# The causal mask added by VectorE instead of TensorE, and two copies a step moved to ScalarE

**Profiler page.** How to read it: one execution, slowest core, us unless ns; L and a number is a source line. 1 busy time by engine, 2 the same in 40 slices (tenths; PEclk the granted TensorE clock), 3 DMA queues, 4 the chain that set the end, 5 groups by cost and what they waited for, 6 DMA issues and landing times.

```text
span 2343.5 us, 40002 instructions; the slowest of 8 cores (2332.8 to 2343.5 us)
## 1 busy us (share of the span) xinstructions
PE 2254.6 (96%) x15040; PEld 1367.3 (58%) x15040; DVE 958.7 (41%) x2066; ACT 625.2 (27%) x1014; POOL 237.9 (10%) x448
## 2 busy tenths in 40 slices
PE   4999999999999999999999879999999899999996
PEld 2888888865666666666666544444444644444443
DVE  0000000007767767777677733222225523333334
ACT  0000000006666666666656630000002400000003
POOL 1000000000100000000000101111110111111110
PEclk8999999999999999999999999999999999999998
DMA  9999999423233222332222219777764455555557
GB/s 159 168 170 171 171 170 169 85 27 48 37 47 45 37 37 37 44 49 37 37 37 37 37 34 196 117 117 116 117 117 56 64 83 81 81 79 82 87 86 290
DMA packets 78088, 214.49 MB, mean 92 GB/s; under 512 B 8784, under 2 KB 11984, under 8 KB 71376
## 3 DMA queue, kind: packets, MB, share of 16 engines
q0 software_dynamic: 63936, 174.19, 49.4%
q1 hardware_dynamic: 13968, 37.76, 5.2%
HBM read 369.30 MB, written 16.78 MB: 165 GB/s over the span
## 4 chain that ended last, share of the span: by engine, by line
PE 94%; DMA 3%; DVE 1%; issue 1%; ACT 1%; another core or an unknown queue 0%; POOL 0%; DVEq 0%; ACTq 0%; POOLq 0%
PE P L387 37%; PE P L350 19%; PE P L332 9%; PE P L335 9%; PE P L460 6%; PE P L481 5%; PE P L500 5%; DMA arena<-xs 2%; PE P L505 1%; PE P L438 1%; DMA arena<-wo 1%; PE P L396 1%; PE P L423 1%; DVE arena L742 0%
## 5 line engine op out<-in xcount | busy, mean ns | idle before, releaser
L387 PE MATMUL P<-arena 128*128 128x512 bf16 x4096 | 908.3, 380 | 11.8 <-DMA arena<-wo 7.6
L387 PEld LDWEIGHTS P<-arena 128*128 128x128 bf16 x4096 | 400.1, 98 | 491.4 <-issue 22.3
L350 PE MATMUL P<-arena 128*128 128x512 bf16 x2048 | 499.9, 379 | 0.7 <-DVE arena L692 0.7
L612 ACT ACTIVATE arena<-arena 128x256 bf16<-128x256 f32 (+7 forms) x256 | 321.6, 1256 | 244.6 <-PE P L460 134.9
L350 PEld LDWEIGHTS P<-arena 128*128 128x128 bf16 x2048 | 200.4, 98 | 204.5 <-issue 0.9
L799 DVE TENSOR_TENSOR arena<-P,arena 128x512 f32<-128x512 f32 x128 | 88.4, 691 | 522.9 <-PE P L396 274.7
L332 PE MATMUL P<-arena 128*128 128x256 bf16 x1984 | 224.1, 274 | 7.4 <-DMA arena<-xs 7.4
L460 PEld LDWEIGHTS P<-arena 128*128 128x128 bf16 x2304 | 157.3, 98 | 117.9 <-issue 46.0
L335 PE MATMUL P<-arena 128*128 128x256 bf16 x1984 | 221.7, 272 | 0.0
L692 DVE CAST arena<-P 128x256 bf16<-128x256 f32 x64 | 27.2, 425 | 464.2 <-PE P L335 416.9
L332 PEld LDWEIGHTS P<-arena 128*128 128x128 bf16 x1984 | 194.9, 98 | 31.7 <-issue 7.6
(11 more groups left out here) (54 smaller groups left out, 1182.5 us busy)
## 6 DMA issues: line engine op xcount, KB each, us to landing
arena<-xs POOLq DMA_DIRECT2D x31, 2048.0 KB, 44.5
arena<-wq POOLq DMA_DIRECT2D x128, 256.0 KB, 7.9
arena<-wt POOLq DMA_DIRECT2D x128, 256.0 KB, 4.4
arena<-wo POOLq DMA_DIRECT2D x120, 256.0 KB, 4.0
arena<-xo SPq DMA_DIRECT2D x64, 256.0 KB, 6.7
out<-arena SPq DMA_DIRECT2D x16, 1024.0 KB, 8.8
arena<-wkv POOLq DMA_DIRECT2D x4, 1024.0 KB, 22.9
arena<-xs POOLq DMA_DIRECT2D x4, 512.0 KB, 25.2
```

The lines of the kernel that those rows point to most:

```text
L350: mm = t.matmul(out, wq[h % 2][:, kc * 128:(kc + 1) * 128], xm[:, 2 * hf:2 * hf + 2, kc, :], start=(kc == 0), stop=(kc == DC - 1))
L387: mm = t.matmul(bank[j], ctx[:, kc, i * 128:(i + 1) * 128], w, start=(kc == 0), stop=last)
L612: sc.activation(dst[:, 0:n], src[:, 0:n], AF.Exp, bias=mx[:, col:col + 1], scale=-1.0, accum_out=ls[:, col:col + 1]).then_inc(S["a_exp"], 1)
```

**Starting point.**

- time, median of 3: 2347.57 us
- lowest and highest of the 3: 2347.02, 2411.8 us
- time of the profiled execution: 2345.38 us
- span of its slowest core (core 3): 2343.5 us
- spans of the eight cores: 2332.8 to 2343.5 us
- TensorE busy: 2254.6 us, 96%
- VectorE busy: 958.7 us, 41%
- ScalarE busy: 625.2 us, 27%
- chain that ended last, by engine: PE 94%, DMA 3%

**Task.**

```python
q = jnp.dot(x, Wq).reshape(b, t, H, HD).transpose(0, 2, 1, 3)      # H = 32, HD = 128
kv = jnp.dot(x, Wkv).reshape(b, t, G, 2, HD)...                    # G = 8 groups, 4 heads each
scores = jnp.einsum('bhqd,bhkd->bhqk', q, k)
scores = jnp.where(causal[None, None], -jnp.inf, scores)
weights = jax.nn.softmax(scores * (1.0 / HD ** 0.5), axis=-1)
ctx = jnp.einsum('bhqk,bhkd->bhqd', weights, v)
x = _layernorm(x + jnp.dot(ctx, Wo) + bo)
x = _layernorm(x + (x @ W.T + bias + lora_out))
```

**Change tried.** The mask matmul is gone. VectorE adds the mask to the last 256 columns of the piece in PSUM (`masked`), then does one other operation, then the pass over the piece (`shifted`), which waits for the addition. Copies 3 and 5 of turned P go to ScalarE, after its second and its third exponential; VectorE keeps copy 4. The order of VectorE's normalisations and reciprocals in a step is shifted so that one stands between each addition and its pass. The waits of the transposes and of the products with V follow.

```diff
--- before.py
+++ after.py
@@ -178,7 +178,7 @@
             + [f"xr{i}" for i in range(QTS)]
             + ["t_kv", "t_q", "t_s", "t_p", "t_pv", "t_g", "t_w", "t_t", "t_h",
                "a_kv", "a_q", "a_exp", "a_p", "a_ctx", "a_h", "a_sd", "a_y", "a_t",
-               "v_ini", "v_kv", "v_s", "v_l", "v_p", "v_pt", "v_n", "v_x", "v_r", "v_bn", "v_mv", "v_rs", "v_nm", "v_y", "v_t"]
+               "v_ini", "v_kv", "v_m", "v_s", "v_l", "v_p", "v_pt", "v_n", "v_x", "v_r", "v_bn", "v_mv", "v_rs", "v_nm", "v_y", "v_t"]
         )
         S = {n: es.enter_context(nc.semaphore(n)) for n in names}
 
@@ -449,13 +449,13 @@
             def turned(d, g):
                 cls, k0, nk = groups(d)[g]
                 p = p_small[cls // 2] if cls % 2 == 0 else p_big[cls // 2]
+                if d == 0 and g == 0:
+                    t.wait_ge(S["mask"], 16)
                 t.wait_ge(S["v_p"], 4 * d + cls + 1)
-                if g == 0 and d >= 1:
-                    t.wait_ge(S["v_pt"], 3 * d)
-                elif 1 <= g <= 3:
-                    t.wait_ge(S["a_p"], 3 * d + g)
-                elif g >= 4:
-                    t.wait_ge(S["v_pt"], 3 * d + g - 3)
+                if g == 5:
+                    t.wait_ge(S["v_pt"], d + 1)
+                elif g >= 1 or d >= 1:
+                    t.wait_ge(S["a_p"], 5 * d + g)
                 for k in range(nk):
                     mm = t.transpose(TURN[:, k * 128:(k + 1) * 128], p[:, (k0 + k) * 128:(k0 + k + 1) * 128],
                                      mask[:, 256:384])
@@ -467,15 +467,14 @@
                 sb, ss = step_tiles(d)
                 if small_one:
                     tile, out, pt = ss, PV_SMALL, pt_small[d % 2]
-                    t.wait_ge(S["a_p"], 3 * d + 1)
-                    t.wait_ge(S["v_pt"], 3 * d + 1)
+                    t.wait_ge(S["a_p"], 5 * d + 4)
 
                     if d >= 1:
                         t.wait_ge(S["a_ctx"], 2 * d)
                 else:
                     tile, out, pt = sb, PV_BIG, pt_big[d % 2]
-                    t.wait_ge(S["a_p"], 3 * d + 3)
-                    t.wait_ge(S["v_pt"], 3 * d + 3)
+                    t.wait_ge(S["a_p"], 5 * d + 5)
+                    t.wait_ge(S["v_pt"], d + 1)
                     t.wait_ge(S["a_ctx"], 2 * d + 1)
                 for kc in range(2 * tile + 2):
                     mm = t.matmul(out, kv[:, g // 4, g % 4, 1, kc * 128:(kc + 1) * 128], pt[:, kc * 256:(kc + 1) * 256],
@@ -496,13 +495,8 @@
                     t.wait_ge(S["a_q"], 4 * p + 4)
                 for w0 in range(0, nk, 512):
                     w1 = min(nk, w0 + 512)
-                    masked = c % 3 != 0 and w1 == nk
                     mm = t.matmul(s_ps(n)[:, w0:w1], qb[p % 2][hh][:, tile * 128:(tile + 1) * 128],
-                                  kv[:, g // 4, g % 4, 0, k0 + w0:k0 + w1], start=True, stop=not masked)
-                if c % 3 != 0:
-                    if n == 1:
-                        t.wait_ge(S["mask"], 16)
-                    mm = t.matmul(s_ps(n)[:, nk - 256:nk], mask[:, 256:384], mask[:, 0:256], start=False, stop=True)
+                                  kv[:, g // 4, g % 4, 0, k0 + w0:k0 + w1], start=True, stop=True)
                 mm.then_inc(S["t_s"], 1)
 
             q = q_products()
@@ -627,7 +621,11 @@
                 exp_row(d, 1)
                 if d >= 2:
                     ctx_out(d - 2, False)
+                if d >= 1:
+                    turned_out(d - 1, 3)
                 exp_row(d, 2)
+                if d >= 1:
+                    turned_out(d - 1, 5)
                 exp_row(d, 3)
                 if d < 59:
                     q_out(5 + d)
@@ -636,6 +634,8 @@
             turned_out(63, 1)
             turned_out(63, 2)
             ctx_out(62, False)
+            turned_out(63, 3)
+            turned_out(63, 5)
             ctx_out(63, True)
             ctx_out(63, False)
 
@@ -692,11 +692,21 @@
                     v.tensor_copy(kv[:, :, t, 1, kc * 128:(kc + 1) * 128],
                                   kv_acc(i, 2 + u).rearrange("p (g c) -> p g c", g=2)).then_inc(S["v_kv"], 1)
 
+
+            def masked(d, c):
+                nk = pieces(d)[c][3]
+                last = s_ps(6 * d + c)[:, nk - 256:nk]
+                v.wait_ge(S["t_s"], 6 * d + c + 1)
+                v.tensor_tensor(last, last, mask[:, 0:256], ALU.add).then_inc(S["v_m"], 1)
+
             def shifted(d, c):
                 hh, tile, k0, nk, cls = pieces(d)[c]
                 n = 6 * d + c
                 col = (d % 2) * 4 + cls
-                v.wait_ge(S["t_s"], n + 1)
+                if c % 3 == 0:
+                    v.wait_ge(S["t_s"], n + 1)
+                else:
+                    v.wait_ge(S["v_m"], 4 * d + (1, 2, 0, 3, 4)[c - 1])
 
                 if cls == 0 and d >= 1:
                     v.wait_ge(S["a_exp"], 4 * (d - 1) + 3)
@@ -741,36 +751,37 @@
                 dst = pt[:, k0 * 256:(k0 + nk) * 256].rearrange("p (k u c) -> p k u c", u=2, c=128)[:, :, cls // 2, :]
                 v.tensor_copy(dst, TURN[:, 0:nk * 128].rearrange("p (k c) -> p k c", c=128)).then_inc(S["v_pt"], 1)
 
+            v.wait_ge(S["mask"], 16)
             for d in range(64):
                 shifted(d, 0)
                 if d >= 1:
                     inverse(d - 1, 2)
+                masked(d, 1)
+                if d >= 1:
+                    normed(d - 1, 2)
                 shifted(d, 1)
                 if d >= 1:
-                    normed(d - 1, 2)
                     inverse(d - 1, 3)
+                masked(d, 2)
+                if d >= 1:
+                    normed(d - 1, 3)
                 shifted(d, 2)
-                if d >= 1:
-                    normed(d - 1, 3)
                 inverse(d, 0)
                 shifted(d, 3)
+                masked(d, 4)
                 normed(d, 0)
-                if d >= 1:
-                    turned_out(d - 1, 3)
                 shifted(d, 4)
                 inverse(d, 1)
+                masked(d, 5)
                 if d >= 1:
                     turned_out(d - 1, 4)
                 shifted(d, 5)
                 normed(d, 1)
-                if d >= 1:
-                    turned_out(d - 1, 5)
             inverse(63, 2)
             normed(63, 2)
             inverse(63, 3)
             normed(63, 3)
-            for g in (3, 4, 5):
-                turned_out(63, g)
+            turned_out(63, 4)
             v.wait_ge(S["ini"], 16)
             v.tensor_scalar(lws, lw, LORA_SCALE, None, ALU.mult).then_inc(S["v_ini"], 1)
 
```

More of the change, by code:

```diff
@@ L747, in dve_program @@
                     inverse(d - 1, 2)
+                masked(d, 1)
+                if d >= 1:
+                    normed(d - 1, 2)
                 shifted(d, 1)
                 if d >= 1:
-                    normed(d - 1, 2)
                     inverse(d - 1, 3)
-                shifted(d, 2)
+                masked(d, 2)
                 if d >= 1:
                     normed(d - 1, 3)
+                shifted(d, 2)
                 inverse(d, 0)
                 shifted(d, 3)
+                masked(d, 4)
                 normed(d, 0)
-                if d >= 1:
-                    turned_out(d - 1, 3)
                 shifted(d, 4)
                 inverse(d, 1)
+                masked(d, 5)
                 if d >= 1:
```

**Estimate beforehand.** The prediction took TensorE to bound the attention stage. From 2347 us it subtracted 28 for the mask matmuls, added 39 for stalls behind copy 5 and 2 for the last steps, giving 2360, shaded to 2357, range 2328 to 2392.

**After the run.** Run time went up by 1.2%.

The changed kernel takes 2376.95 us (median of 10 runs; 2347.49 us before). The ratio is 1.0118, with a 95% interval of 1.0098 to 1.0139: 1.2% slower. 256 matmuls are gone from the engine that bounds the kernel, and it is slower by about 28 us. In some executions one half of the chip ran at a lower clock (granted 0.84 in one of them, against 0.99) and took longer; the ratio, the profiles and the times of the runs further down are those of the others.

What follows compares the result with a forecast made beforehand.

Steps and rivals of the forecast that it cites:

- TensorE bounds the attention stage, and the mask matmuls are worth 28 us: Attention stage: TensorE's matmuls run without a gap; removing 256 mask matmuls of 0.11 us wins at most 28 us (1.2%).
- Copy 5 on ScalarE makes TensorE stand 2.4 us in four steps: ScalarE, ahead of the fourth exponential: delays next step's copy 0; four steps lose 2.4 us, save 1.7; 39 us against 28.
- VectorE's idle time holds the additions, few new waits: VectorE: 256 additions add about 109 us, 128 copies (71 us) leave; 38 us busier over some 830 us, few new waits.
- last five steps: End of the attention stage, with no query products to fill TensorE: the last steps may lose another 1 to 3 us.
- exponentials may start sooner: ScalarE's exponentials may often start sooner than assumed, so the summed 2360 us was shaded to 2357.
- The other side, 2325 us: Strongest opposing case: ScalarE frees the buffer as early, slack at copy 0 is larger in most steps; most of 28 us stays.

**Why the prediction was right in kind and 20 us short.**

The prediction was 2357 us with a range of 2328 to 2392; measured were 2377 us, against 2347 before.

**The main cause.** The change is slower because the copy of the sixth group of transposes (copy 5) now stands on ScalarE ahead of the fourth exponential. The next step's first copy has to wait behind both and behind the copy of the query product, and TensorE waits for that first copy before its second group of transposes: 39.5 us of gaps in 59 steps, 4.2 us before the change. With this copy alone put back on VectorE the gaps fell to 5.5 us and the kernel took 2347.4 us instead of 2377. With the same operations on every engine and only the 0.57 us query copy moved behind the first copy, the gaps fell to 13.0 us and it took 2352.7 us.

**TensorE bounds the attention stage, and the mask matmuls are worth 28 us.** The first part held: before the change TensorE was busy 199.5 of 200 us in the middle of the stage. The second part, the time that 256 matmuls of 0.11 us hold TensorE, was called the most that could be won, but was taken in full into the sum. With the matmuls left out and nothing in their place the kernel was 20 us faster, not 28. Some 5 us are given back at the copies, for which a faster TensorE asks earlier, and the last steps gained nothing.

**Copy 5 on ScalarE makes TensorE stand 2.4 us in four steps.** Right in mechanism and size. Forecast for copies of 1024, 768, 512 and 256 elements were 0.8 to 0.9, 0.7, 0.5 and 0.4 us; measured gaps are on average 1.11, 0.70, 0.37 and 0.49 us, which is 0.91, 0.63, 0.37 and 0.46 more than before and 2.4 us in sum. What made it foreseeable: one idle time in the timeline before showed that the exponential already waited for the same transposes, so what goes ahead of it is added nearly in full (the exponential now begins 0.91 us after the start of a copy that takes 1.01). The slack was read from one step, as the 0.28 us from the end of the next step's first copy to the transposes that need it, and there luck had a part. The shortest such distance in the traces, found wherever TensorE waited, is 0.14 us, so the slack in that step was 0.13 us. It was also the exception of its kind: in 14 of the 15 steps of that kind TensorE already stood 0.21 us for this copy before the change, with no slack at all. In the steps of the other three kinds the distance was 0.37 to 0.38 us, a slack of 0.22 to 0.23 us, but for two steps that had none.

**VectorE's idle time holds the additions, few new waits.** The busy time came out as forecast: it rose by 33 us (958.7 to 991.4), where 38 were expected. (The 71 us for the copies that leave took the mean of three copies a step; the two that leave average 0.49 us, so 63 us in sum, and nothing turns on it.) The few new waits are the step that failed as reasoning, though the final kernel hides it. With the mask alone moved, and all copies where they had been, the kernel took 2380.8 us, 32 us more than before, with 41 us of gaps before the fifth group of transposes, where there had been 3.3. Busy time was no guide: VectorE stood idle at the very moment. Its next operation was the addition to a score piece that TensorE had not yet made, and the finished transposes that it could have copied stood behind it. Putting that copy ahead of the addition brought 2347.7 us and 4.6 us of gaps. In the change as made the trap is avoided in another way, since the copy has moved to ScalarE. So the change holds one move that saves 33 us of a new loss (copy 3) and one that costs 30 us (copy 5). The prediction treated the two copies as one item and did not see the first effect. The parts do not add up: the mask alone costs 32 us, the two copies alone cost 33 us, and together they cost 28, not 65.

**The terms that were too small.** Up to the last five steps the saving is 59 x 0.427 = 25 us. Against it stand 35 us before the second group of transposes, as forecast, and 14 us of smaller gaps that the sum did not have: 2.9 us before the first group of transposes, 1.2 before the third, 5.0 before the fifth and 4.5 before the sixth. That gives 24, and the two traces show 23 us. With the copies alone moved, the gaps before the first and the fifth group had already grown by 2.8 and 3.2 us, so most of these two comes from the copies. The growth before the sixth group (1.2 to 5.7 us) is shown by neither part alone (1.8 us with the copies, 1.6 with the mask); no run isolates its cause. For the last five steps 1 to 3 us were forecast and 6.6 us measured (64.6 to 71.2 us). There no query products fill TensorE; with the mask alone moved these five took 73.7 us, with the copies alone 67.6. That the additions cost time there because they lie on the way from scores to exponential is likely, and not shown. The last 3 us of the miss are the shading "exponentials may start sooner", which nothing in the rows supported.

**The other side, 2325 us.** It needed slack at the next step's first copy in most steps. There were 0.22 to 0.23 us in three of the four kinds of step and none in the fourth, too little for a copy of 0.37 to 1.01 us. And the 28 us were not there to be kept: even with the sixth group's copy back on VectorE the kernel took 2347.4 us, no less than before, since the gaps had grown by 19 us in sum and the last five steps by 5 us, against 25 us of matmuls taken out.

**What to carry to other kernels.**

When an operation is inserted into an in-order engine's list, ask two things of every operation behind it: was its input ready while the engine now stands waiting for another, and was the operation that it is put ahead of already waiting for the same event? The first made 41 us of gaps on an engine that had idle time, the second added a copy's length to a chain with 0.2 us of slack or none; neither shows in busy shares. The first went away by moving one operation forward in the list (41.4 to 4.6 us), the second by giving the copy back to VectorE (39.5 to 5.5 us) and in good part by moving another operation out of the chain (39.5 to 13.0 us).

Split a change that moves several things into its parts before judging it. Here one of the two moved copies was the cure for the moved mask and the other the cause of the loss. And read slack from many steps, not from one: here the step that was read was the exception of its kind.

**What the runs showed of the hardware.**

A copy of 128x1024 bf16 out of PSUM takes 0.69 us on VectorE and 1.01 us on ScalarE, so a copy of this size that changes engine grows by half; one of 128x256 goes from 0.28 to 0.37 us, by a third. An fp32 addition of 128x256 in PSUM takes 0.43 us. From the end of a copy to the start of the transposes that wait for it 0.14 us pass, before the change as after it. The Trainium skill, page "VectorE: DVE Perf Modes", section "The perf-mode tier table (the rule you actually need)", puts a copy with a PSUM operand at up to twice the base rate and an operation on two tensors with a PSUM operand at the base rate. The trace agrees as far as it goes: VectorE's copies go from 0.28 us at 256 elements to 0.69 us at 1024, 0.53 ns an element, and the 256-element addition takes as long as a 512-element copy (0.42 us). But the copies are bf16 and the addition is fp32, and VectorE's cast of 256 fp32 elements out of PSUM, which reads one tensor only, takes 0.42 us too. So the runs do not show whether the second tensor or the fp32 type sets the addition's rate.

The Trainium skill, page "Perfetto Trace Analysis", section "Optimizing Scalar/DVE Operations", says that offloading to ScalarE may make sense if VectorE is saturated. VectorE was not (140.2 of 200 us busy), and with the two copies alone offloaded the kernel was 33 us slower.
